# Row of maxima in two attention stages: one lane copied by ScalarE, three lanes repeated by VectorE

### What does this kernel compute?

```python
H, D, C1, C2, S, M, B, W = (16, 32, 128, 64, 256, 64, 2, 4)
def _mha(x, y, wq, wk, wv, ...):
    xn = _ln(x, lnx_g, lnx_b)
    yn = _ln(y, lny_g, lny_b)
    q = jnp.einsum('bsc,hcd->bhsd', xn, wq)
    k = jnp.einsum('btc,hcd->bhtd', yn, wk)
    v = jnp.einsum('btc,hcd->bhtd', yn, wv)
    a = jax.nn.softmax(jnp.einsum('bhsd,bhtd->bhst', q, k) * D ** (-0.5), axis=-1)
    if causal:
        a = a * mask
    o = jnp.einsum('bhst,bhtd->bhsd', a, v)
    ...
x = _ln(xx, ln1_g, ln1_b)
x = x + _mha(x, x, ..., causal=True)
x = _ln(x, ln2_g, ln2_b)
return x + _mha(x, ee, ..., causal=False)
```

### What was edited?

In both stages ScalarE copies the turned 8 x 512 rows to lane 0 only. A new VectorE instruction, `max_rows`, waits for that copy and repeats lane 0 of these partitions to lanes 1 to 3 within SBUF; TensorE's second score product of lane 1 waits for it on a new semaphore. In self attention VectorE issues it after the second of the four maxima of the last unit of a step, in wide attention after the projection of a step and before its last two maxima. The same edits are made to both stages (the second with four slots for n in place of three):

```diff
+        s_mr = b.sem("max_rows")
...
                 if kt == 0 and lane == 0:
                     b.A.done(pe, ("nm", n))
+                if kt == 0 and lane == 1:
+                    pe.wait_ge(s_mr, n + 1)
...
             def max_row(n):
                 bank = b.A.read(a, ("nm", n)).bitcast(BF16)
-                a.activation(qs[STK:STKM, n % 3, :, :], bank[STK:STKM, 0:T].unsqueeze(1).to_broadcast([8, 4, T]), ACT.Copy)\
+                a.activation(qs[STK:STKM, n % 3, 0, :], bank[STK:STKM, 0:T], ACT.Copy)\
                     .then_inc(b.A.free, 1)
...
+            def max_rows(n):
+                b.A.done(v, ("nm", n))
+                v.tensor_copy(qs[STK:STKM, n % 3, 1:4, :],
+                              qs[STK:STKM, n % 3, 0, :].unsqueeze(1).to_broadcast([8, 3, T])).then_inc(s_mr, 1)
...
             for piece in everything(0):
                 largest(piece)
+            max_rows(0)
             for piece in everything(1)[:8]:
                 largest(piece)
...
                 for piece in todo[:2]:
                     largest(piece)
+                if kt == 3 and n + 1 < STEPS:
+                    max_rows(n + 1)
                 mid(*divmod(i, PER))
                 for piece in todo[2:]:
                     largest(piece)
...
                 negate(n)
+            max_rows(0)
             for i in range(STEPS):
...
                 if i + 4 < STEPS:
                     project(i + 4)
+                if i + 1 < STEPS:
+                    max_rows(i + 1)
...
                 for piece in todo[2:]:
                     largest(piece)
```

More of the change, by code:

```diff
@@ L2280, in exps @@
                     b.A.done(pe, ("nm", i))
+                if lane == 1:
+                    pe.wait_ge(s_mr, i + 1)
                 bank = b.A.fill(pe, ("st", i, lane))
@@ L2418, in max_row @@
                 bank = b.A.read(a, ("nm", n)).bitcast(BF16)
-                a.activation(qs[STK:STKM, n % 4, :, :], bank[STK:STKM, 0:T].unsqueeze(1).to_broadcast([8, 4, T]), ACT.Copy)\
+                a.activation(qs[STK:STKM, n % 4, 0, :], bank[STK:STKM, 0:T], ACT.Copy)\
                     .then_inc(b.A.free, 1)
@@ L2582, in negate, with max_rows @@
                 v.scalar_tensor_tensor(lo, mx[:, n % 2, :, :], -1.0, hi, ALU.mult, ALU.subtract).then_inc(s_nm, 1)
+            def max_rows(n):
+                b.A.done(v, ("nm", n))
+                v.tensor_copy(qs[STK:STKM, n % 4, 1:4, :],
+                              qs[STK:STKM, n % 4, 0, :].unsqueeze(1).to_broadcast([8, 3, T])).then_inc(s_mr, 1)
             def divide(n):
```

### What did one profiled run look like?

The page is one execution under the profiler, slowest core; times in us unless marked ns, Lnnn a source line. Parts: engine busy times, 40 slices in busy tenths (PEclk is TensorE's granted clock), DMA queues, the critical chain, the costliest instruction groups (busy, mean ns, idle before and its releaser), DMA issues. The chain is left out here.

```text
span 1367.9 us, 19224 instructions
## 1 busy us (share of the span) xinstructions
PE 1143.8 (84%) x6788; PEld 740.8 (54%) x6788; DVE 855.3 (63%) x2247; ACT 671.2 (49%) x1057; POOL 344.7 (25%) x343
## 2 busy tenths in 40 slices
PE   5897989984998988989995698887589977896894
PEld 3343878872443544545443375654467765583434
DVE  6744888996867757756622556334467664757636
ACT  3665545543466565565662268765323211423661
POOL 4212200000135344344533225443200010004112
PEclk9996999996699999999996669989699966896995
DMA  5312000005455335335200476420100000002101
GB/s 161 94 24 87 12 1 1 1 1 161 101 139 138 93 93 124 93 93 132 69 1 1 133 207 178 122 71 1 52 0 1 1 15 15 1 1 61 28 21 31
DMA packets 53038, 87.59 MB, mean 64 GB/s; under 512 B 10071, under 2 KB 16351, under 8 KB 52559
## 3 DMA queue, kind: packets, MB, share of 16 engines
q1 hardware_dynamic: 52287, 85.92, 23.3%
q10 hardware_dynamic: 656, 0.44, 0.1%
HBM read 51.59 MB, written 27.49 MB: 58 GB/s over the span
## 5 line engine op out<-in xcount | busy, mean ns | idle before, releaser
L2013 DVE TENSOR_REDUCE s_score_max<-banks 128x1 f32<-128x512 f32 x256 | 166.4, 685 | 87.5 <-PE banks L1658 86.8
L1854 ACT ACTIVATE s_weights<-banks 128x512 f32<-128x512 f32 x256 | 140.5, 595 | 109.7 <-PE banks L1676 109.1
L1658 PE MATMUL banks<-s_k_stack,s_q_stack 96*128 96x512 f32 x256 | 113.5, 454 | 21.3 <-DVE s_score_max L2013 14.0
L1965 POOL TENSOR_TENSOR s_masked<-s_weights,consts 128x512 f32<-128x512 f32 x64 | 82.2, 1284 | 191.9 <-ACT s_weights L1854 191.9
L1676 PE MATMUL banks<-s_q_stack,s_k_stack 104*128 104x512 f32 x256 | 115.1, 456 | 13.1 <-ACT s_q_stack L1845 8.0
L399 POOL TENSOR_TENSOR rstd<-var_eps,consts 128x4 f32<-128x4 f32 x28 | 29.6, 1059 | 312.8 <-DVE var_eps L391 307.0
L1676 PEld LDWEIGHTS banks<-s_q_stack,s_k_stack 104*128 104x128 f32 x256 | 49.5, 195 | 85.9 <-ACT s_weights L1854 62.8
L1518 POOL TENSOR_TENSOR rstd<-var_eps,consts 128x4 f32<-128x4 f32 x24 | 24.4, 1015 | 270.4 <-DVE var_eps L1510 155.7
L1658 PEld LDWEIGHTS banks<-s_k_stack,s_q_stack 96*128 96x128 f32 x256 | 52.4, 205 | 46.8 <-DVE s_score_max L2013 30.3
L1292 ACT ACTIVATE e_gate_silu<-e_gate_clipped 128x512 f32<-128x512 f32 x64 | 40.4, 631 | 68.9 <-DVE e_gate_clipped L1361 68.9
L1213 PEld LDWEIGHTS banks<-e_w,e_hidden 128*128 128x128 f32 x512 | 66.6, 193 | 8.3 <-issue 1.8
(11 more groups left out here) (420 smaller groups left out, 2946.3 us busy)
## 6 DMA issues: line engine op xcount, KB each, us to landing
s_q_stack<-qk_scratch SPq DMA_DIRECT2D x48, 256.0 KB, 4.1
s_k_stack<-qk_scratch SPq DMA_DIRECT2D x48, 256.0 KB, 6.3
w_q_stack<-qk_scratch SPq DMA_DIRECT2D x48, 256.0 KB, 4.2
qk_scratch<-w_q_parts SPq DMA_DIRECT2D x32, 256.0 KB, 2.5
qk_scratch<-normT_hi SPq DMA_DIRECT2D x26, 256.0 KB, 2.0
qk_scratch<-normT_lo SPq DMA_DIRECT2D x26, 256.0 KB, 2.3
L0x_q_stack<-L0x_q_parts SPq DMA_DIRECT2D x48, 64.0 KB, 2.0
qk_scratch<-s_weights SPq DMA_DIRECT2D x12, 256.0 KB, 2.4
```

Of the source, the lines that this page charges most:

```text
L1658: pe.matmul(bank, qs[0:STK, n % 3, lane, t * P:t * P + P], ks[0:STK, n % 3, lane, :], start=True, stop=True)\
L1854: a.activation(weights(i)[:, lane, :], bank, ACT.Exp, scale=scale).then_inc(b.A.free, 1)
L1965: g.tensor_tensor(pm[:, i % 2, :, :], weights(i)[:, :, kt * P:(kt + 1) * P], core.K("mask").unsqueeze(1).to_broadcast([P, 4, P]), ALU.mult ...
L2013: v.tensor_reduce(mx[:, n % 2, t, lane:lane + 1], bank, AX, ALU.max).then_inc(b.D.free, 1)
```

### What were the times without the change?

| | |
|---|---|
| Time, median of 3 runs | 1362.65 us (1358.93 to 1364.64) |
| Time of the profiled execution | 1369.55 us |
| Span of the profiled execution | 1367.9 us |
| Granted clock of TensorE, mean | 0.88 |
| TensorE matmul, busy | 1143.8 us (84%) |
| VectorE, busy | 855.3 us (63%) |
| ScalarE, busy | 671.2 us (49%) |
| GpSimd, busy | 344.7 us (25%) |
| Self attention, 420 to 670 us: PE, DVE, ACT busy of 250 us | 227.3, 165.9, 149.8 us |
| Wide attention, 800 to 890 us: PE, DVE, ACT busy of 90 us | 81.1, 46.1, 69.7 us |

### Faster or slower?

About level: a run takes 0.5% more time than it did.

| | before | after |
|---|---|---|
| Time, median | 1362.65 us of 7 (1358.93 to 1366.08) | 1368.93 us of 7 (1366.74 to 1372.53) |
| Ratio, 95% interval | | 1.005 [1.003, 1.007] |
| Time of the profiled execution; its span | 1369.55 us; 1367.9 us | 1366.74 us; 1365.1 us |

The change made the kernel slower by half a per cent, about 6 us. The profiled execution of before happened to take 1369.55 us, above all seven of its timed runs, so the two spans can't be set against each other and the comparison goes by stages.

What follows compares the result with a forecast made beforehand. TensorE was taken to set the pace in both attentions, other engines showing as short waits. 1362.65 us less 11.8 us of waits for ScalarE's copy plus 3 us for VectorE's copy gave about 1354 us, between 1343 and 1364.

Steps and rivals of the forecast that it cites:

- ScalarE's copy gets shorter and its waits go: Both attentions: ScalarE's copy of the turned maxima falls from 1.87 to 0.595 us, about 1.27 us less per step.
- the size of VectorE's copy: Both attentions: VectorE's copy of 1536 elements within SBUF takes 1 to 2 us, at most 2.2 us.
- the 11.8 us of waits for ScalarE's copy come back nearly whole: TensorE's waits for ScalarE's copy, 8.0 and 1.9 us in self attention, 1.9 us in wide, are nearly all regained.
- 3 us charged for VectorE's copy: Between a unit's second and third maxima, VectorE usually waits for TensorE; where it is late the copy adds, 3 us.
- The strongest way to the other side: VectorE's 2.2 us copy delays third and fourth maxima in most of 32 steps; about 1370 us; slower by over 0.5%: 0.12.

### Why was the prediction wrong?

It forecast 1354 us, faster by 0.6%; the kernel took 1368.93 us, slower by 0.5%.

- **The main cause** of the measured outcome is VectorE's new copy of three lanes in wide attention. It takes 1.75 us in every step (some 7 us at full clock), on an engine whose work TensorE waits for in turn. With this copy added in wide attention and ScalarE's copy left as it was, the kernel took 1374.87 us against 1363.16 us, 11.7 us more. With ScalarE's copy shortened in twelve of the sixteen steps and no copy on VectorE, it took 1357.89 us, 5.3 us less. The change has both halves, and the first is the larger; together they come to about the 6.3 us lost. Each of these numbers holds waits and clock together.

- **Right: ScalarE's copy gets shorter and its waits go.** It was priced at 0.595 us and measured 0.59 us, and TensorE no longer waits for it in either stage.

- **Right: the size of VectorE's copy.** It was put at 1 to 2 us with a bound of 2.2 us and took 1.75 us.

- **Wrong: the 11.8 us of waits for ScalarE's copy come back nearly whole, and no more than that.** In self attention, where 9.9 of them lay, the change alone took 1364.22 us, ratio 1.0009 [0.9989, 1.0028]: no gain. TensorE's waits for ScalarE's copy vanished, 9.3 us in the stretch compared, and its waits for VectorE's maxima (the largest score of each row, which VectorE takes from the banks of the first scores, those with the queries on the partitions) rose from 13.6 to 21.5 us there. How much of this rise the new copy on VectorE made, and how much would have come with the shorter ScalarE copy alone, was not separated. In wide attention the error went the other way: 1.9 us of waits were counted, and the shorter copy in twelve of sixteen steps gave back 5.3 us (by the interval 1.1 to 6.8). In its trace TensorE's idle time was about that of before, 12.7 us against 12.9 and 15.1 us, and its matmuls took 114.9 us at a granted clock of 0.91 against 119.5 us at 0.89 and 120.3 us at 0.87. Waits do not show that gain; whether the shorter copy brings the higher clock, one trace doesn't tell.

- **Wrong, and the step that decided: 3 us charged for VectorE's copy.** That figure came from self attention and was taken for both stages: the copy was said to sit where VectorE usually waits for TensorE, and wide attention's own order was not looked at. A step there is shorter, 9.2 us on average (138.3 us between the first and the last of 16 copies) against 22.6 us in self attention, and TensorE has two banks for the first scores. In the changed kernel VectorE was at the projection of later queries until 815.5 us, the copy until 817.3 us, and only then the maximum that frees a bank, so TensorE stood for 1.40 us before the next step's first scores. In the kernel before it waited 0.84 to 1.06 us at that place for the queries' DMA, so not all of the new wait is a loss. Where 3 us had been charged for both stages, the copy added to wide attention alone cost 11.7 us (some of it perhaps because VectorE there waits for a ScalarE copy of 1.87 us), and in self attention the new waits for maxima were 7.9 us.

- **Neither of two places on VectorE avoids the loss.** With the change in wide attention alone and VectorE's copy put ahead of the projection, where VectorE had been idle, the waits for maxima went, and the kernel still took 1372.28 us, ratio 1.0053 [1.0032, 1.0075]. VectorE now freed the projection's bank later, and TensorE's wait to put the turned output into it was 7.2 us in all, against 3.5 us with the copy behind the projection. A place behind the last maxima of a step wasn't tried. Nor is it the first step alone, whose wait for the copy was 1.6 us: with that step as before the ratio was 1.0059 [1.0036, 1.0082].

- **Not foreseen: part of the loss is paid in clock.** In the changed kernel's trace wide attention took 138.3 us between its first and last copy, against 134.6 us before. TensorE was idle 0.8 us longer, and its matmuls took 2.9 us longer, at a granted clock of 0.85 against 0.89. Against another trace of the same stage as before (133.2 us, 0.87) it was 3.0 us of idle time and 2.1 us of matmuls. After 2.8 us of idle time in 14 us, in two waits of 1.4 us, TensorE ran 13.5 us at 1.2 GHz instead of 2.4 GHz. With the change in wide attention alone, the runs at a mean granted clock of 0.882 to 0.883 took 1367.1 to 1368.0 us, about 4 us more than the kernel before, and nine of twelve runs, at 0.875 to 0.879, took 1371.7 to 1375.9 us; in one of these, 24 us at 1.2 GHz followed the same two waits. With the copy ahead of the projection, 13 us at 1.2 GHz followed a wait of 3.60 us. The section "HAM oscillation — how this bites in real kernels" of the Trainium skill's page "TensorE: Matmul & The Clock Gate" tells of waits for DMA after which the next products run at the low clock; the stretch after the wait of 3.60 us agrees in kind, though that wait was for VectorE. It stays open why a given run has the stretch and another has not, and which waits bring it: with VectorE's copy added and nothing removed TensorE was idle longest, 23.6 of 146.3 us, and the mean clock of the runs was still 0.883 to 0.886.

- The strongest way to the other side, as the prediction named it, was that VectorE's copy runs at 2.2 us beside GpSimd and delays the next maxima in most of the 32 steps, at 0.6 us a step and about 1370 us. The delayed maxima are what the runs show, but the loss is in wide attention only, and the copy took 1.75 us each time. That 1370 us came close to the measured 1368.93 us is luck: 0.6 us in most of 32 steps would add 10 to 19 us, not 7.

### What carries over to other kernels?

Before work is moved from one engine to another, look at the receiving engine's order in each loop separately: what stands behind the new instruction, and which bank its delay keeps occupied. Share of busy time does not tell this; VectorE was 63% busy, and in wide attention 1.75 us more on VectorE in each step cost more than 1.28 us less on ScalarE gave back. And a sum of waits for one instruction does not tell what shortening it returns: in self attention 9.3 us of such waits went and 7.9 us came as others, and in wide attention 5.3 us came back where the waits had summed to 1.9 us. Run the two halves of such a move, the relief alone and the load alone, before believing their difference.

### What did the runs show of the hardware?

VectorE's copy of 8 x 1536 elements within SBUF, on 8 of the 128 partitions, took 1.748 us (median), 1.14 ns for each element of a partition, and 1.748 to 1.751 us in all 32 instances in both stages. The Trainium skill's page "VectorE: DVE Perf Modes", section "What auto-detection actually checks", would let such a copy (one source, both ends in SBUF, equal outer counts of 3 as the kernel writes them) run in a mode of two elements in a cycle, if the mode is enabled for the instruction. By half of the time measured here that would be an estimated 0.9 us. The trace shows no such speed. Why was not tried: the source row that is read three times, the fp32r output, and counts that may be issued otherwise than written are possible reasons, and none is shown.
